# Folding the setup of a two-layer attention and expert kernel into its first attention

**Trace summary.** One profiled execution on the slowest core, in us unless ns is written; L12 is line 12 of the kernel. 1 busy time (PEld: TensorE's weight loads), 2 busy tenths in 40 slices (PEclk: granted clock), 3 DMA queues, 4 the chain that ended last, 5 costly groups with the idle time before them and its releaser, 6 DMA issues. The chain is left out here.

```text
span 1012.9 us, 25302 instructions
## 1 busy us (share of the span) xinstructions
PE 927.1 (92%) x7420; PEld 833.0 (82%) x7421; DVE 493.1 (49%) x2085; ACT 504.0 (50%) x1434; POOL 412.5 (41%) x534
## 2 busy tenths in 40 slices
PE   2799999688999999669999799998999999999993
PEld 2588888477999999647788599997999999999993
DVE  3588878654333343259999562212332323232315
ACT  2487778332333344259999453343434344343433
POOL 1877787301455555445665240001333333232314
PEclk9799999899999999869999799999999999999997
DMA  5866564187122222235221099000110111111107
GB/s 180 273 190 209 179 197 147 39 295 245 53 72 70 70 68 71 70 88 174 87 73 53 19 377 329 2 11 17 33 40 31 38 35 36 36 36 36 36 17 254
DMA packets 101322, 108.54 MB, mean 107 GB/s; under 512 B 9064, under 2 KB 87546, under 8 KB 100986
## 3 DMA queue, kind: packets, MB, share of 16 engines
q1 hardware_dynamic: 92272, 85.15, 26.1%
q0 software_dynamic: 8064, 22.03, 6.7%
q10 hardware_dynamic: 906, 0.37, 0.1%
HBM read 86.02 MB, written 21.50 MB: 106 GB/s over the span
## 5 line engine op out<-in xcount | busy, mean ns | idle before, releaser
L1844 PEld LDWEIGHTS experts_bank<-xT,wp 128*128 128x128 f32 x1968 | 236.4, 195 | 8.7 <-issue 4.6
L1844 PE MATMUL experts_bank<-xT,wp 128*128 128x128 f32 x1968 | 237.2, 278 | 4.0 <-DVE wp L1924 4.0
L1895 ACT ACTIVATE Hn<-experts_bank,vecT 128x128 f32<-128x128 f32 x312 | 114.3, 367 | 168.1 <-PE experts_bank L1844 146.5
L1776 POOL DMA_INDIRECT token_outputs<-yb,dst x84 | 95.1, 1132 | 215.2 <-DVE yb L1936 215.2
L1455 POOL DMA_INDIRECT rows<-token_rows,src x84 | 90.5, 1077 | 220.2 <-DVE dst L1450 119.4
L1854 PE MATMUL experts_bank<-w,Hn 128*128 x624 | 142.8, 382 | 0.0
L1936 DVE TENSOR_TENSOR yb<-experts_bank,b 128x256 f32<-128x256 f32 x84 | 35.7, 425 | 211.1 <-PE experts_bank L1854 211.1
L1924 DVE COPY wp<-w 128x1024 f32 x123 | 87.5, 712 | 96.7 <-PE experts_bank L1844 95.5
L1854 PEld LDWEIGHTS experts_bank<-w,Hn 128*128 128x128 f32 x624 | 115.4, 190 | 15.9 <-issue 0.2
L1895 ACT ACTIVATE hid<-experts_bank,vecT 128x128 f32<-128x128 f32 x180 | 65.6, 367 | 102.8 <-PE experts_bank L1854 77.6
L1854 PE MATMUL experts_bank<-w,hid 128*128 x360 | 85.0, 379 | 0.0
(11 more groups left out here) (266 smaller groups left out, 1461.6 us busy)
## 6 DMA issues: line engine op xcount, KB each, us to landing
fs<-in_fside_Bx16xSxS_dram SPq DMA_DIRECT2D x32, 512.0 KB, 4.4
w<-in_L_ffn_w_dram SPq DMA_DIRECT2D x28, 512.0 KB
w<-in_L_ffn_Wfc_dram SPq DMA_DIRECT2D x8, 1024.0 KB, 13.8
w<-in_L_ffn_Wproj_dram SPq DMA_DIRECT2D x8, 1024.0 KB, 12.6
ctx<-in_ctx_dram SPq DMA_DIRECT2D x32, 128.0 KB, 4.9
token_rows<-Hn SPq DMA_DIRECT2D x32, 128.0 KB, 3.1
keys_values<-WT SPq DMA_DIRECT2D x16, 256.0 KB, 3.8
y<-token_outputs SPq DMA_DIRECT2D x16, 256.0 KB, 3.2
```

The lines of the kernel that those rows point to most:

```text
L1776: pool.indirect_dma_start(out=c["yg"], out_offset=bass.IndirectOffsetOnAxis(ap=routing["dst"][:, n:n + 1].bitcast(U32), axis=0), in_=yb[n ...
L1844: last = pe.matmul(HB[f % 4][:, 0:P], piece[:, i, (f % CF) * P:(f % CF + 1) * P], xT[par][:, i], start=(i == 0), stop=(i == DC - 1))
L1895: act.activation(hid[par][:, f], HB[f % 4][:, 0:P], moe.act, bias=bias).then_inc(hid_ready, 1)
```

**Old kernel.**

- median of 3 runs: 1013.5 us (1013.17 to 1015.44)
- the profiled execution's own time: 1014.64 us
- its span: 1012.9 us
- TensorE busy: 927.1 us, 92% of the span
- first TensorE work of the setup: at 16.98 us
- scores of block 0, block 1: at 36.96 and 44.14 us
- end of the first attention: about 198.5 us

**Computes.**

```python
def _layernorm(x, axis=-1, eps=1e-05):
    m = jnp.mean(x, axis=axis, keepdims=True)
    v = jnp.var(x, axis=axis, keepdims=True)
    return (x - m) / jnp.sqrt(v + eps)
...
    q = (query @ Wq.T + bq).reshape(B, T, H, D).transpose(0, 2, 1, 3)
    k = (key @ Wk.T + bk).reshape(B, S, H, D).transpose(0, 2, 1, 3)
    v = (value @ Wv.T + bv).reshape(B, S, H, D).transpose(0, 2, 1, 3)
    scores = jnp.einsum('bhtd,bhsd->bhts', q, k) * scale
    scores = scores + attn_mask[None, None, :, :]
    scores = jnp.where(pad, -jnp.inf, scores)
    scores = scores + spatial_bias + directional_bias
    probs = jax.nn.softmax(scores, axis=-1)
    out = jnp.einsum('bhts,bhsd->bhtd', probs, v)
    return out.transpose(0, 2, 1, 3).reshape(B, T, E) @ Wo.T + bo
...
x = x + _L0_xattn_ref(_layernorm(x), ctx_1024, ctx_1024, fside_Bx16xSxS2_0, fside_Bx16xSxS2_0, mask_BxS2_bf0, fside_SxS2_0, ...)
x = x + _L0_ffn_ref(_layernorm(x), ...)
x = x + _L1_xattn_ref(_layernorm(x), ctx_1024, ctx_1024, mask_SxS2_bk0, ...)
x = x + _L1_ffn_ref(_layernorm(x), ...)
```

**Modification.**

`setup` and its barrier are gone, and what it did is spread over the engines' lists in `attention0`:

- The loads stand in the order in which block 0 and block 1 need them. The matrices have a semaphore each and land in buffers that are idle then: the first layer's in `ET`, the second layer's in `fs`, which come free at the end.
- `x` comes in five groups of 1, 3, 4, 4 and 4 blocks (`LN_GROUPS`). Each group has its own statistics on DVE (`ln_scales`) and its own power and product on GpSimd (`root`): group 0 first of all, group 1 within the minima of block 0, groups 2 to 4 between `k_out` and `divide` of steps 0 to 2.
- The mask rows are built for block 0 first, and for blocks 1 to 15 between `k_out` of block 0 and its minima.
- The second layer's four matrices and its tables are turned in the last two steps. Wv and Wo of the first layer are turned in step 0, after the scores of block 0 and at the step's end.
- `load_b2` moves from block 0 to block 4.

The instructions after `attention0` are the same as before.

SP's list at the start, before: all of `X`, then all matrices (`wst`, in the program's order of layers), then the barrier.

The diff, cut to its core:

```diff
+LN_GROUPS = ((0, 1), (1, 4), (4, 8), (8, 12), (12, 16))
...
-            setup(nc, sem, alloc, a, c)
-            end_phase()
...
-            pe.wait_ge(loaded_w, 16 * len(mats))
...
+            load_w(0)
+            load_x(0)
+            load_w(1)
+            load_ctx(0)
...
+            load_fs(0, 0)
+            load_w(2)
+            load_x(1)
+            load_fs(0, 1)
+            load_w(3)
+            load_ctx(1)
+            load_fs(1, 0)
+            load_fs(1, 1)
+            for g in range(2, len(LN_GROUPS)):
+                load_x(g)
...
+            for b in range(2, B):
+                sp.wait_ge(in_done, b - 1)
+                load_ctx(b)
                 for half in two:
-                    if b >= 2:
-                        sp.wait_ge(mn_ready[2 * half + 1], b - 1)
-                    heads = slice(8 * half, 8 * half + 8)
-                    sp.dma_start(fs[par][:, heads], a["fside_Bx16xSxS2_0"][b].rearrange("h t s -> t h s")[:, heads]
-                                 ).then_inc(fs_loaded[par][half], 16)
-                if b >= B - E:
-                    load_w2(sp, moe, weights, b - (B - E))
-                if b == 0:
+                    sp.wait_ge(mn_ready[2 * half + 1], b - 1)
+                    load_fs(b, half)
+                load_w2(sp, moe, weights, b - (B - E))
+                if b == 4:
...
+            for half in two:
+                sp.wait_ge(mn_ready[2 * half + 1], B - 1)
+                for m in (4 + 2 * half, 5 + 2 * half):
+                    load_w(m)
...
+            def root(g):
+                some = slice(*LN_GROUPS[g])
+                pool.wait_ge(var_ready, g + 1)
+                pool.tensor_tensor(c["rstd"][:, some], c["nmr"][:, some], c["mhalf"][:, some], ALU.pow).then_inc(root_step, 1)
+                pool.wait_ge(root_step, 2 * g + 1)
+                pool.tensor_tensor(c["nmr"][:, some], nmean[:, some], c["rstd"][:, some], ALU.mult).then_inc(root_step, 1)
...
+            root(0)
             normed(0)
-            normed(1)
             for i in two:
                 pool.memset(vaug[i][:], 1.0).then_inc(vones_ready, 1)
+            bias(0, 0)
...
+            bias(0, 1)
+            root(1)
+            normed(1)
+            add_bo(0)
             normed(2)
...
+                    if group_of(b + 3) > group_of(b + 2):
+                        root(group_of(b + 3))
...
+            def turn_w(m):
+                pe.wait_ge(w_loaded[m], 16)
+                if m == 3:
+                    pe.wait_ge(w_ready, 3)
+                elif m in (4, 5):
+                    pe.wait_ge(mn_ready[3], B)
+                elif m > 5:
+                    pe.wait_ge(w_ready, m - 1)
+                for ci in range(DC):
+                    for co in range(DC):
+                        last = pe.transpose(w_bank[m][:, (ci * DC + co) * P:(ci * DC + co + 1) * P],
+                                            w_in[m][:, co, ci * P:(ci + 1) * P], c["ident"][:])
+                last.then_inc(w_turned, 1)
...
+                if b == 0:
+                    turn_w(2)
+                    project_v(0)
...
+                if b == 0:
+                    turn_w(3)
+                if b == B:
+                    turn_w(4)
+                    turn_w(5)
+                    turn_vec1()
+                if b == B + 1:
+                    turn_w(6)
+                    turn_w(7)
...
+            def ln_scales(g):
+                first, end = LN_GROUPS[g]
+                dve.wait_ge(x_loaded[g], 16)
+                for b in range(first, end):
+                    last = dve.bn_stats(c["ST"][:, b], c["X"][:, b])
+                last.then_inc(ln_step, 1)
+                dve.wait_ge(ln_step, 2 * g + 1)
+                for b in range(first, end):
+                    last = dve.bn_aggr(c["MV"][:, b], c["ST"][:, b])
+                last.then_inc(ln_step, 1)
+                dve.wait_ge(ln_step, 2 * g + 2)
+                dve.tensor_scalar(nmean[:, first:end], c["MV"][:, first:end, 0], -1.0, None, ALU.mult)
+                dve.tensor_scalar(c["nmr"][:, first:end], c["MV"][:, first:end, 1], EPS, None, ALU.add).then_inc(var_ready, 1)
...
+            ln_scales(0)
+            tables()
+            dve.wait_ge(small_loaded, 32)
+            dve.tensor_scalar(amh[:], amh[:], 0.5, None, ALU.mult).then_inc(amh_ready, 1)
+            mask(0, 1, 2)
...
+                if b == -1:
+                    mask(1, B, 3)
+                if 0 <= b < len(LN_GROUPS) - 2:
+                    ln_scales(b + 2)
...
+                if b == -1:
+                    ln_scales(1)
...
+                if b == -1:
+                    v_out(0)
+                if b == B:
+                    second_mask()
+                if b == B + 1:
+                    vec1_out()
```

269 lines of the change are left out of this document (135 added, 134 removed).

**Forecast.** TensorE idles through the setup, then is busy for 138.3 of 140 us, so early shifts carry through. 12.1 - 0.4 - 0.8 - 3.2 - 0.3 - 1.2 = 6.2 us, taking the median from 1013.5 to 1007.3; range 1000 to 1013.5.

**After the run.** Change in run time: -0.77%.

The changed kernel takes 1006.36 us (median of 4 runs, 1005.58 to 1007.61) against 1013.76 for the kernel before (median of 4; the 1013.5 above is of the first three): a ratio of 0.9923 (95% interval 0.9909 to 0.9936). The forecast was 1007.3. The spans of the two profiled executions are 1005.9 and 1012.9 us.

The account below looks back on a forecast made before the run.

Parts of the forecast that it names:

- the 23 us: Start of attention: scores of block 0 forecast at 14.0 us, 23.0 us earlier than before.
- a chain between the blocks: Between blocks 0 and 1: mask, minima, statistics, power and normalising delay bring(1) to 24.1, leaving 14.8 us of 23.0.
- signs of being right: Block 0 scores at 13–15 us, block 1 at 30–34; TensorE wait 5–8; held mask; slow step-2 operation; later steps unchanged.
- signs of being wrong: Block 1 scores before 28 us, x, Wk or bias over 2 us off the line, or clock low past block 2.
- the line of 290 KB per us: Initial loads: landing times from X's quarters' rate; Wk at 5.4 us, second half of block 0's bias at 12.8.
- late-loads rival: Initial loads: transfers run at half the rate, 4.5 to 5.5 us lost, 1012.3 us; chance 0.13.
- 12.1: Start of attention: microseconds by which scores of block 1 come earlier, at 32.1 us.
- Groups 2 to 4: Steps 0 to 2: later statistics on VectorE lose 0.4, 0.8 and 3.2 us, the last including a small operation's hold.
- quick rival: Start and step 2: bias misses mask, clock stays up, block 0 fast, small operations escape; all four 1000.6 us; chance 0.21.
- The rest: Later attention: load_b2 beside block 4 loses 0.3 us; second-layer transposes at the end lose 1.2.
- Two readings of the clock: Kernel before: granted clock read as rising at 35.35 us and falling at 25.3.
- the 5.9 of losses: Attention after block 1's scores: losses of 0.4, 0.8, 3.2, 0.3 and 1.2 us subtracted in the sum.

Follow-up runs that it names:

- without the minima in it: Changed kernel with the mask of blocks 1 to 15 behind v of block 0 and ln_scales(1) moved ahead of the minima; 999.29 us, ratio 0.9845.
- the mask later: Changed kernel with the mask of blocks 1 to 15 moved from ahead of block 0's minima to behind v_out(0); 1003.68 us, ratio 0.9894.

**Why the prediction was right.**

**The mechanism held.** It said that most of the 23 us goes back into a chain between the blocks, named its links, and forecast a wait of TensorE of 5 to 8 us ended by `normed(1)` (6.86 measured), the mask held beside GpSimd's addition (3.26 us), and a clock that falls again and costs the next row (8.0 from `bring(1)` to the scores forecast, 7.79 measured). The links came out near: `ln_scales(1)` 1.7 (23.27 to 24.96), the power of three columns 0.88 for 0.9, power to `bring(1)` 2.0 for 2.1. (The power is not 0.2 us a column with a fixed part on top: it took 0.57 for one column, 0.88 for three, 1.03 for four and 2.94 for sixteen, so about 0.16 a column and 0.4 fixed.) The experiments took the chain apart and got its price back: without the mask in it 0.9894, without the minima in it 0.9845.

**Not all of its own signs came.** Of the signs of being right, the wait, the held mask and the later steps came. The scores of block 0 (16.44) and of block 1 (34.70) lie outside 13 to 15 and 30 to 34, and no small operation took over 2 us in step 2 (0.21). And one of the signs of being wrong came: Wk and the bias landed 2.7 and 3.3 us off the line. So the chain was understood, and the closeness of the total (1006.36 for 1007.3) is luck, as the terms show.

**Loads: mis-sized.** The step was the line of 290 KB per us, taken from four large transfers in a row. It gave Wk at 5.4 and the second half of block 0's bias at 12.8; they came at 8.1 and 16.1. The line left out bv and bo (256 KB on ACT's queue), and from 4 to 8 us the rate was 199 GB/s where x had gone at 348 before: a rate taken from one kind of load did not carry over to others. `bring(0)` was 1.8 us late by it; the scores of block 0 were 2.4 late, with 0.65 from a longer row behind `bring(0)` (6.65 for 6.0). The late bias did the rest: it is its end at 18.45 and not at 15.2 that put the minima at 21.58 instead of 18.5. The late-loads rival thus came about in part; its price of 4.5 to 5.5 was 2.7 at block 1's scores (9.44 for 12.1).

**Groups 2 to 4: mis-sized the other way.** Forecast 0.4, 0.8 and 3.2; measured 0.0, 0.34 and 0.50. In the first two the rest of the step seems to have hidden the statistics; no run took that apart. The 3.2 rested on a small operation being held in step 2, by a margin of 0.05 us between 1.9 and 1.85. In this profile it got through by a margin as small, and with 0.35 us more ahead of it the step lost 5.2 us. The mechanism was right, its price too low (the clock was not in it), and whether it strikes was not to be told from the rows. The quick rival named the escape, as one of four things that had to go well; with such a margin it was as likely as the hold, and the sum took the hold in whole. (Without the hold its terms give 0.84, where it writes 1.0.)

**The rest.** `load_b2` cost nothing (block 4 to 15: 8.60 to 8.61). The end of the attention lost 0.30, not 1.2: the transposes of two matrices took 1.07 us at the high clock where 1.54 was taken from rows at the low one. That explains 0.5 of the 0.9; no experiment took this place apart.

**Two readings of the clock** were off by a little: 0.65 in the window of 35 to 36 us and 0.73 in that of 25 to 26 are means of 0.50 and 1.00, so the clock rose at 35.7 and fell at 25.5, and not at 35.35 and 25.3. Windows of 0.2 us of the kernel before show the same. Nothing in the sum changes by it.

**Behind the attention** nothing was forecast to change, and 1.3 us went, net: 8.31 at `turn_h(15)`, 7.0 at the end. It is no single loss. The lead is 8.46 us at the first route matmul, 7.83 at the first experts, 8.04 at the start of the second attention, 8.70 at that of the work behind it, 7.66 at that of the second experts, and 7.0 at the end, and the code is the same there. What differs, where the rows show it, is how long the granted clock stays at 0.50 where TensorE starts again after a wait. The first 64 matmuls of the second experts take 10.26 us, and 9.01 in the kernel before and in all of the experiments' kernels but one (7.38 with the mask later). The 10 us from the first of them in the changed kernel, and below in the kernel before (the clock is the third number from the end):

```profile
688.73:698.73 10.00, 10.00 (x64) 10.00 (x65) 2.53 (x4) 5.08 (x15) 0.66 (x1) 0.70 0.10 28
```

```profile
696.56:706.56 10.00, 10.00 (x71) 9.90 (x72) 3.39 (x6) 5.76 (x16) 1.17 (x2) 0.83 0.07 20
```

In the same way the 6.8 us from the first route matmul have a mean clock of 0.51, and 0.65 in the kernel before, and 0.8 us go there. Such differences come and go between executions of the same code; the medians lie 7.4 us apart.

**The sum.** 12.1 was 9.4 (2.7 too much), the 5.9 of losses were 1.1 (4.8 too much), and 1.3 went behind: 6.2 - 2.7 + 4.8 - 1.3 = 7.0. Three errors of one to five microseconds cancelled, and that is luck. The range, 1000 to 1013.5, was wide enough for each of them alone.

**What to carry to other kernels.**

When a serial setup is folded into a pipeline, write out the chain that the second item of work then hangs on, link by link, and empty it of all that the second item doesn't need; here a mask and two groups of minima in it took back half of the gain (0.77% left of 1.55%). A wait of TensorE is priced with the row behind it at the low clock, and a gap at the start may be worth filling with idle matmuls, though their own worth in time was not isolated here. Small VectorE operations on SBUF go where GpSimd is quiet, or to GpSimd itself: their price is up to the length of the GpSimd instruction that runs beside them (2.36 us here), and then the clock. And a load's rate is read from loads of its own kind.

**What the runs showed of the hardware.**

- A hold of 2.0 us on a four-column operation (with 0.4 us of added work ahead of it) became 5.2 us of step time: TensorE idled for 2.64 us, and the granted clock was 0.50 for some 6 us after it.
- The hold goes both ways: GpSimd's addition took 3.86 us instead of 2.35 beside a two-input VectorE addition that had started first, and that addition 4.19 instead of 2.16 where GpSimd's had.
- With ten transposes of the identity (2.6 us of TensorE's time) ahead of it, work at 5.49 us had the high clock's durations; in the other kernels without `setup` these began between 13 and 24 us.
- In the same window of 4 to 8 us the transfers moved 348 GB/s in the kernel before and 199 in the changed one.
- The granted clock reads 1.00 in every window of the changed kernel's first 20 us, in which Wk's four transposes take 1.11 us, against 0.66 with ten added transposes ahead of them. There only durations tell the clock.
